# Two gate pieces of the next tile ahead of the down product, and VectorE's row rounding ahead of the residual sum

### What is the reference?

```python
def _L0_attn_ref(x, ...):
    k = jnp.einsum('bth,oh->bto', k_in, Wk)      # k_in, v_in, r_in mix x with the row before
    v = jnp.einsum('bth,oh->bto', v_in, Wv)
    r = jax.nn.sigmoid(jnp.einsum('bth,oh->bto', r_in, Wr))
    def step(carry, kv):
        num, den = carry
        k_t, v_t = kv
        e = jnp.exp(time_first + k_t)
        out_t = (num + e * v_t) / (den + e)
        ek = jnp.exp(k_t)
        return ((td * num + ek * v_t, td * den + ek), out_t)
    ...
    return jnp.einsum('bth,oh->bto', r * wkv, Wo) + bo

def _L0_ffn_ref(x, w_gate, w_up, w_down):
    gate = fp4_linear(x, w_gate)
    y = fp4_linear(x, w_up)
    h = jax.nn.silu(gate) * y
    return fp4_linear(h, w_down)

h = _layernorm(x, axis=-1) * (1 + ca) + sa
x = x + ga * _L0_attn_ref(h, ...)
h = _layernorm(x, axis=-1) * (1 + cb) + sb
x = x + gb * _L0_ffn_ref(h, ...)
```

### What does the change do?

On TensorE, pieces 0 and 1 of tile `g+1` are issued ahead of the down product of tile `g`, so that a step begins with pieces 2 and 3. Each of pieces 0 and 1 waits for the silu and the gated product that free its banks in the tile before. The r product moves from bank 0 to bank 4, which it shares with k, and waits until the exponential has read k. On VectorE, the gated products 0 and 1 stand together at the start of a step, the scaling of the down product's result (`fin`) comes after the first part of `q0`, and the second part of `qx` comes ahead of the last gated product. On GpSimd, the sum of residual and bias waits for `xq_v` of the next row in place of `hq_v` 8, and the first norm's factors move behind the scale parts. On ScalarE, silu 1, the squares, the first norm and the exponential change places. On SyncE, the transpose of `xT` stands ahead of the store.

```diff
--- before.py
+++ after.py
@@ -105,7 +105,7 @@
 
         bank = [ctx.enter_context(nc.psum_tensor(f"bank{i}", [P, 512], F32)) for i in range(8)]
         bank16 = [b[:, :].bitcast(F16) for b in bank]
-        ps_k, ps_v, ps_r, ps_o, ps_t = bank[4], bank[5], bank[0], bank[6], bank[7]
+        ps_k, ps_v, ps_r, ps_o, ps_t = bank[4], bank[5], bank[4], bank[6], bank[7]
 
         ps_inv = [ps_t[:, n * NBH:(n + 1) * NBH] for n in range(3)]
 
@@ -812,17 +812,17 @@
                                                        ).then_inc(ht_in[part], 16)
 
                     transposes(0, 0, 5)
+                    if runs(n):
+                        if runs(g):
+
+                            sp.wait_ge(gu_t, nth(sp, gu_t, g))
+                        sp.wait_ge(xq_v, nth(sp, xq_v, n))
+                        sp.dma_start_transpose(xT[:, :, :, :].rearrange("p a k n -> p (a k) n"),
+                                               hxl[:, :, :].rearrange("p a n -> p (a n)")).then_inc(xt_in, 16)
                     if runs(o):
                         sp.wait_ge(fin_p, nth(sp, fin_p, o))
                         sp.dma_start(tile_of(ot, o), x2[:, o[1] % 4, :]).then_inc(stored[o[1] % 4], 16)
                     transposes(1, 5, IC)
-                    if runs(n):
-                        if runs(g):
-
-                            sp.wait_ge(gu_t, nth(sp, gu_t, g))
-                        sp.wait_ge(xq_v, nth(sp, xq_v, n))
-                        sp.dma_start_transpose(xT[:, :, :, :].rearrange("p a k n -> p (a k) n"),
-                                               hxl[:, :, :].rearrange("p a n -> p (a n)")).then_inc(xt_in, 16)
                     if j in (-5, -4):
                         r = j + 5
                         sp.wait_ge(wd_v, wd_done(r, 4))
@@ -864,8 +864,6 @@
                         pool.wait_ge(rwh_s, nth(pool, rwh_s, p3))
                         nc.gpsimd.tensor_tensor(rw[:, cp, 1, oc:oc + 2, :], th[:, :, :], rw[:, cp, 0, oc:oc + 2, :],
                                                 ALU.subtract).then_inc(rwl_p, 1)
-                    if runs(q):
-                        ln1_factors(pool, q)
                     if runs(later(g, 5)):
                         low_inputs(later(g, 5), (0, 1, 2))
                     if fills(g):
@@ -878,10 +876,12 @@
                     if runs(n):
                         pool.wait_ge(xq_v, nth(pool, xq_v, n, 1))
                         scale_parts(pool, NB, 2, SQ, xq_p, lambda k: count(xq_p, n, k))
+                    if runs(q):
+                        ln1_factors(pool, q)
                     if runs(n2):
 
-                        if runs(g):
-                            pool.wait_ge(hq_v, nth(pool, hq_v, g, 8))
+                        if runs(n):
+                            pool.wait_ge(xq_v, nth(pool, xq_v, n))
                         pool.wait_ge(xr_in[n2[1] % 4], came(pool, n2, 4))
                         pool.wait_ge(tab_in, reg(pool, (t + (n2[1] // SEQ + 1)) * 16))
                         nc.gpsimd.tensor_tensor(x2[:, n2[1] % 4, :], x2[:, n2[1] % 4, :], tab[:, 0, :], ALU.add).then_inc(bias_p, 1)
@@ -943,6 +943,7 @@
                     n, n2, p3, p4, n5, q = (later(g, k) for k in (1, 2, 3, 4, 5, 6))
                     if runs(g):
                         silu(g, 0)
+                        silu(g, 1)
                     if runs(p3):
 
                         cp, oc = (p3[1] // 2) % 2, 2 * (p3[1] % 2)
@@ -950,30 +951,29 @@
                             act.wait_ge(o_t, nth(act, o_t, (t, 2 * (p3[1] // 2) - 3)))
                         act.wait_ge(wkv_v, nth(act, wkv_v, p3))
                         nc.scalar.copy(rw[:, cp, 0, oc:oc + 2, :], th[:, :, :]).then_inc(rwh_s, 1)
-                    if runs(g):
-                        silu(g, 1)
                     if runs(n5):
                         high_inputs(n5, (0, 1, 2))
                     if fills(g):
                         act.wait_ge(wd_v, wd_done(j + 5, 4))
                         square(down_sq, down_row).then_inc(wd_s, 1)
                     if runs(g):
+                        square_half(g, 0)
                         silu(g, 2)
-                        square_half(g, 0)
-                    if runs(q):
-                        ln1_normal(act, q)
                     if runs(n):
                         act.wait_ge(xq_v, nth(act, xq_v, n, 4))
                         square(sqx[:, :], hx[:, :]).then_inc(xq_s, 1)
                     if runs(g):
                         silu(g, 3)
-                        square_half(g, 1)
+                    if runs(q):
+                        ln1_normal(act, q)
                     if runs(p4):
 
                         if past(later(p4, -1)):
                             act.wait_ge(wkv_v, nth(act, wkv_v, later(p4, -1)))
                         act.wait_ge(kvr_t, nth(act, kvr_t, p4, 1))
                         nc.scalar.activation(ek[:, :, :], both(ps_k), ACT.Exp, scale=1.0 / (SX * SW)).then_inc(exp_s, 1)
+                    if runs(g):
+                        square_half(g, 1)
                     if runs(p4):
                         if past(later(p4, -1)):
                             act.wait_ge(rwl_p, nth(act, rwl_p, later(p4, -1)))
@@ -1025,16 +1025,9 @@
                         quantise(dve, k, hx[:, :], hx[:, :], sqx, NB, 2, hxl[:, 0, :], hxl[:, 1, :],
                                  xq_v, lambda k: count(xq_v, n, k), pairs=True, inv_ps=ps_inv[2], ready=lambda: dve.wait_ge(xq_p, nth(dve, xq_p, n)))
 
-                    if runs(o):
-
-                        dve.wait_ge(dn_t, nth(dve, dn_t, o))
-                        if past(later(o, -1)):
-                            dve.wait_ge(fin_p, nth(dve, fin_p, later(o, -1)))
-                        dve.wait_ge(gb_in, (t + (o[1] // SEQ + 1)) * 16)
-                        nc.vector.scalar_tensor_tensor(fin[:, :], ps_o[:, :], 1.0 / (SQ * SW), tab[:, 4, :],
-                                                       ALU.mult, ALU.mult).then_inc(fin_v, 1)
                     if runs(g):
                         gated(g, 0)
+                        gated(g, 1)
                     if runs(q):
                         ln1_stats(dve, q)
                     if runs(n5):
@@ -1042,13 +1035,20 @@
                     if fills(g):
                         quantise_down(j + 5)
                     if runs(g):
-                        gated(g, 1)
                         if runs(n5):
 
                             dve.wait_ge(hT_s, nth(dve, hT_s, n5))
                         dve.wait_ge(h2_v, nth(dve, h2_v, g, 2))
                         for k in range(1, 5):
                             q0(k)
+                    if runs(o):
+
+                        dve.wait_ge(dn_t, nth(dve, dn_t, o))
+                        if past(later(o, -1)):
+                            dve.wait_ge(fin_p, nth(dve, fin_p, later(o, -1)))
+                        dve.wait_ge(gb_in, (t + (o[1] // SEQ + 1)) * 16)
+                        nc.vector.scalar_tensor_tensor(fin[:, :], ps_o[:, :], 1.0 / (SQ * SW), tab[:, 4, :],
+                                                       ALU.mult, ALU.mult).then_inc(fin_v, 1)
                     if runs(n):
                         dve.wait_ge(aff_p, nth(dve, aff_p, n))
                         if runs(n5):
@@ -1057,15 +1057,24 @@
                             qx(k)
                     if runs(g):
                         dve.wait_ge(hq_s, nth(dve, hq_s, g, 1))
+                        gated(g, 2)
                         q0(5)
                         q0(6)
-                        gated(g, 2)
 
                         if past(later(g, -1)):
                             for s in ht_in:
                                 dve.wait_ge(s, nth(dve, s, later(g, -1)))
                         q0(7)
                         q0(8)
+                    if runs(n):
+                        dve.wait_ge(xq_s, nth(dve, xq_s, n))
+                        qx(5)
+                        qx(6)
+                        if past(later(n, -1)):
+                            dve.wait_ge(xt_in, nth(dve, xt_in, later(n, -1)))
+                        qx(7)
+                        qx(8)
+                    if runs(g):
                         gated(g, 3)
                         dve.wait_ge(h2_v, nth(dve, h2_v, g, 4))
                         for k in range(1, 5):
@@ -1089,14 +1098,6 @@
                             dve.wait_ge(o_p, nth(dve, o_p, later(n2, -1)))
                         nc.vector.bn_stats(st2[:, 0:6], x2[:, n2[1] % 4, :]).then_inc(o_v, 1)
                         aggregate(dve, st2, o_v, count(o_v, n2, 3))
-                    if runs(n):
-                        dve.wait_ge(xq_s, nth(dve, xq_s, n))
-                        qx(5)
-                        qx(6)
-                        if past(later(n, -1)):
-                            dve.wait_ge(xt_in, nth(dve, xt_in, later(n, -1)))
-                        qx(7)
-                        qx(8)
                     if runs(p4):
```

(55 more changed lines are left out.)

### What did one profiled run look like?

The page is one execution under the profiler, slowest core; times in us unless marked ns, Lnnn a source line. Parts: engine busy times, 40 slices in busy tenths (PEclk is TensorE's granted clock), DMA queues, the critical chain, the costliest instruction groups (busy, mean ns, idle before and its releaser), DMA issues.

```text
span 2316.2 us, 51017 instructions
## 1 busy us (share of the span) xinstructions
PE 2155.0 (93%) x14272; PEld 1404.5 (61%) x14272; DVE 2088.3 (90%) x3228; ACT 1334.2 (58%) x2786; POOL 1274.8 (55%) x1805
## 2 busy tenths in 40 slices
PE   5354799999999999999999999999999999999987
PEld 1243566666666666666666666666666666666643
DVE  6669899999999999999999999999999999999865
ACT  4466665666656665566656666566655666566211
POOL 5345555655566555665556555665556655565331
PEclk9567899999999999999999999999999999999998
DMA  6320122222222222222222222222222222222221
GB/s 190 119 74 10 45 62 54 69 57 64 63 49 72 59 64 63 64 56 61 63 55 68 57 64 63 67 59 55 62 63 64 57 60 63 71 56 48 53 48 44
DMA packets 302451, 146.84 MB, mean 63 GB/s; under 512 B 266929, under 2 KB 266929, under 8 KB 301113
## 3 DMA queue, kind: packets, MB, share of 16 engines
q1 hardware_dynamic: 297984, 143.28, 25.3%
q10 hardware_dynamic: 4160, 0.02, 0.1%
HBM read 63.47 MB, written 16.86 MB: 35 GB/s over the span
## 4 chain that ended last, share of the span: by engine, by line
PE 81%; DVE 5%; issue 4%; POOL 2%; ACT 1%; DMA 1%; DVEq 0%; SPq 0%; POOLq 0%; ACTq 0%
PE bank L1186 56%; PE bank L1283 18%; PE bank L1202 6%; PE bank L269 1%; POOL mixed L842 1%; DVE tq L358 1%; DVE amax L350 1%; DMA h2T<-h2l 1%; DVE h2l L365 0%; DVE nq L360 0%; DVE h L1134 0%; DVE h L356 0%; DVE bank L354 0%; ACT sq L370 0%; POOL rw L865 0%
## 5 line engine op out<-in xcount | busy, mean ns | idle before, releaser
L1186 PE MATMUL bank<-w_gu,xT 128*128 128x352 f16 x6144 | 929.1, 313 | 14.1 <-DMA xT<-hxl 10.6
L1186 PEld LDWEIGHTS bank<-w_gu,xT 128*128 128x128 f16 x6144 | 601.1, 98 | 341.1 <-DMA xT<-hxl 11.0
L1186 PE MATMUL bank<-mixed,w_pr 128*128 128x256 f16 x4608 | 516.4, 273 | 6.8 <-POOL mixed L842 6.8
L1186 PEld LDWEIGHTS bank<-mixed,w_pr 128*128 128x128 f16 x4608 | 452.2, 98 | 73.9 <-ACT mixed L927 7.1
L1283 PE MATMUL bank<-w_dn,h2T 128*128 128x512 f16 x2112 | 475.6, 384 | 20.7 <-DMA h2T<-h2l 15.5
L1283 PEld LDWEIGHTS bank<-w_dn,h2T 128*128 128x128 f16 x2112 | 207.8, 99 | 264.9 <-DMA h2T<-h2l 19.3
L934 ACT ACTIVATE sg<-bank 128x352 f32<-128x352 f32 x256 | 118.5, 463 | 323.9 <-PE bank L1186 323.3
L292 ACT ACTIVATE before<-bank,a_before 128x128 f32<-128x128 f32 x768 | 274.7, 480 | 16.2 <-ACT before L285 12.8
L420 POOL TENSOR_SCALAR st<-st 128x1 f32<-128x1 f32 x128 | 122.2, 955 | 283.6 <-DVE st L416 280.0
L292 ACT ACTIVATE mixed<-bank,a_now 128x128 f32<-128x128 f32 x768 | 278.1, 549 | 0.0
L370 ACT ACTIVATE sq<-h 128x704 bf16<-128x704 f32 x128 | 100.7, 787 | 274.5 <-DVE h L356 274.3
(11 more groups left out here) (118 smaller groups left out, 3091.9 us busy)
## 6 DMA issues: line engine op xcount, KB each, us to landing
xa<-in_L_attn_x_dram SPq DMA_DIRECT2D x64, 256.0 KB, 2.7
x<-in_L_attn_x_dram SPq DMA_DIRECT2D x64, 256.0 KB, 2.8
out_dram<-x SPq DMA_DIRECT2D x64, 256.0 KB, 2.0
tab<-mod_dram SPq DMA_DIRECT2D x8, 1024.0 KB, 4.6
h2T<-h2l SPq DMA_TRANSPOSE x256, 2.7
x<-in_L_wmod_dram SPq DMA_DIRECT2D x3, 1024.0 KB, 5.2
mixed<-in_L_wmod_dram SPq DMA_DIRECT2D x3, 1024.0 KB, 5.9
tab<-in_L_ffn_w_gate_dram SPq DMA_DIRECT2D x11, 256.0 KB, 4.7
```

What stands on the lines that cost most here:

```text
L1186: last = nc.tensor.matmul(out, left[k][a], right[k][b], start=(k == 0 and i == 0), stop=(k == n - 1 and i == 2))
```

### What were the times without the change?

| | |
|---|---|
| median of 3 runs | 2320.36 us (2319.1 to 2321.88) |
| the profiled execution's own time | 2318.02 us |
| its span in the profile | 2316.2 us |
| TensorE matmul busy | 2155.0 us, 93% |
| VectorE busy | 2088.3 us, 90% |
| ScalarE busy | 1334.2 us, 58% |
| GpSimd busy | 1274.8 us, 55% |
| mean granted TensorE clock | 0.964 |
| chain that ended last | TensorE 81%, VectorE 5%, issue 4% |

### What happened to the run time?

New time over old: 1.0163, so slower.

| | before | after |
|---|---|---|
| median | 2319.73 us (2318.92 to 2321.88, 4 runs) | 2355.99 us (2349.81 to 2363.18, 4 runs) |
| ratio of after to before | | 1.0163, 95% interval 1.0146 to 1.018 |
| span of the profiled execution | 2316.2 us | 2352.2 us |

What follows compares the result with a forecast made beforehand. TensorE was taken to bound the steady part at 32.33 us a tile. From 2320.4 us, 12 us of tail gain was subtracted and 3 us of boundary waiting added, giving 2311.4 us, range 2303 to 2325 us.

Steps and rivals of the forecast that it cites:

- a tail 12 us shorter: Last four tiles: gate pieces fill idle time before the down products, net of new waits; estimated gain 12 us.
- loop boundaries 3 us longer: At each of seven loop boundaries TensorE waits 0.4 us, 3 us in all, added to the time.
- The steady tile: The 55 or so steady tiles: TensorE bounds them at 32.33 us each, and they can't get shorter.
- the ring of VectorE, GpSimd and ScalarE: Steady tiles: ring exceeds 32.33 us by 0.3 us, pacing 56 tiles; 17 us more, 2328 us; chance of slower 0.22.
- VectorE's lateness: Loop boundaries: first gated piece ended only 2 us before TensorE needs it; 0.4 us of TensorE waiting expected at each.
- idle time in front of the last down products: 20.7 us in all, nearly all in the last four tiles; three down products get 7.2 us of work in front.
- new waits of 2 to 4 us: Tail, three steps: moved gate pieces wait for the next row's transposed tile, about 11 us after piece two starts.

### Why was the prediction wrong?

The change was forecast to bring the kernel from 2320.4 to 2311.4 us, by a tail 12 us shorter and loop boundaries 3 us longer. It took 2355.99 us, ratio 1.0163. The cause of the loss is in two places that have little to do with the steady tiles. Filling the pipeline takes 20.5 us longer, because the first norm's factors come late on GpSimd and the r product shares a bank with k. The six places where the loop branches back take 20.5 us longer, 12.6 us of it because the change moved the loop's start in TensorE's instruction stream. The last tiles give back 5.0 us.

**The steady tile: right.** The forecast said that TensorE bounds it and that it can't get shorter. It takes 32.33 us before and after. The fear that the ring of VectorE, GpSimd and ScalarE would become longer than that did not come true. In the changed kernel VectorE's first two gated products of a step end 1.4 us before TensorE starts on the banks they free (23.41 + 0.95 us against 25.76 us, all after 1000 us), and the normalised row starts 2.6 us after the statistics, where it started 5.4 us after them before:

```profile
1013.57 0.18 DVE L416 BATCH_NORM_AGGREGATE st<-st 128x2 f32<-128x6 f32 x1
...
1016.32 0.93 ACT L991 ACTIVATE hx<-x,st 128x512 f32<-128x512 f32 x1
...
1023.41 0.95 DVE L1135 SCALAR_TENSOR_TENSOR h<-bank,sg 128x352 f32<-128x352 f32 x2
...
1025.76 7.32 PE L1187 MATMUL bank<-w_gu,xT 128*128 128x352 f16 x48
```

**The head: left out of the sum.** The forecast priced neither the r product's new wait, for the exponential that frees the bank it now shares with k, nor the move of the first norm's factors on GpSimd. Neither costs anything in a steady tile, and the sum had no term at all for the time in which the pipeline fills. While the pipeline fills, VectorE rounds a row of down weights in each step and GpSimd makes its scales, and the factors now stand behind that work. So the normalised row is late, behind it the exponential, behind that the r product (one wait of 18.5 us), and behind that the transpose from which the next step's inputs come. With the factors alone put back the kernel took 2330.55 us; with the r product alone in a bank of its own during the fill it took 2336.94 us. It takes both parts to close the ring. With the factors back, the shared bank alone did no harm: TensorE still waited 20.3 us for the exponential, yet the fill was 1.8 us shorter than before the change. With the banks apart, the late factors alone cost 4.0 us of the 20.5.

**The loop boundaries: 20.5 us where 3 us were forecast.** The forecast took VectorE's lateness as the only cost of a boundary and put it at 0.4 us, seven times; the loop branches back six times. Two costs are there:

- 12.6 us come from where the loop starts in TensorE's instruction stream, which the change moved from instruction 2412 to 2511. Two matmuls go through after the branch, and the next come 3.0 to 3.5 us after the branch's end, about as long as the branch itself; then the granted clock is low (0.50 from 1126 to 1128 us at the boundary looked at). With 24 idle instructions ahead of the loop in the changed kernel, this went at all six boundaries and the kernel took 2345.06 us in place of 2355.99. With 99 in the kernel before, which put its loop at 2511 too, the unchanged kernel rose from 2318.15 to 2345.52 us. That the place of the loop's start is the cause is shown by these two. The record of the branch itself takes 3.3 to 3.8 us in the changed kernel where it is taken, and 0.08 us where the loop is left. Why a stall about as long follows it is not shown: no record says what TensorE waits for there. The matmuls that go through before it, two in the changed kernel and one in the moved kernel before, whose first step has one wait more, fit one place in the stream: both counts end eight instructions on from 2511.
- 7.9 us are left with the loop's start moved: about 1.3 us at each of the six boundaries. VectorE has no work for 2.4 to 2.8 us at its entry into its own loop, and its first instructions are now the ones that TensorE's first piece in the loop waits for (0.9 to 1.8 us). Before, TensorE had two pieces to do at that point, which did not wait for it. This is the effect that the forecast meant, and put at 0.4 us.

That VectorE's entry was the whole cause was refuted: with the two gated products ahead of the loop's end, TensorE's wait for VectorE was gone and the kernel took 2356.07 us, as the changed one with 2355.99.

**The tail: 5.0 us where 12 us were forecast.** The forecast filled the idle time in front of the last down products with gate pieces and expected new waits of 2 to 4 us in each of three steps. These waits came to 12.3 us, and 12 us of gain does not follow from the forecast's own terms either: 15.6 us filled, less three waits of 2 to 4 us, leaves 3.6 to 9.6 us. TensorE's timeline of the kernel before, the down products of tiles 60, 61 and 62:

```profile
2209.92 5.10 PE L1283 MATMUL bank<-w_dn,h2T 128*128 128x512 f16 x15 [2.57 <-DVE ekv L1077]
2216.65 4.06 PE L1283 MATMUL bank<-w_dn,h2T 128*128 128x512 f16 x18 [1.63 <-DMA h2T<-h2l]
...
2240.18 5.10 PE L1283 MATMUL bank<-w_dn,h2T 128*128 128x512 f16 x15 [2.57 <-DVE ekv L1077]
2246.92 4.06 PE L1283 MATMUL bank<-w_dn,h2T 128*128 128x512 f16 x18 [1.64 <-DMA h2T<-h2l]
...
2271.23 5.53 PE L1283 MATMUL bank<-w_dn,h2T 128*128 128x512 f16 x15 [5.93 <-DMA h2T<-h2l]
2278.03 4.06 PE L1283 MATMUL bank<-w_dn,h2T 128*128 128x512 f16 x18 [1.27 <-DMA h2T<-h2l]
```

In the changed kernel these waits, 15.6 us together, gave way to waits of the gate pieces for the transposed row (the row at 2294.97 is pieces 2 and 3 of tile 62):

```profile
2251.55 9.01 PE L1187 MATMUL bank<-w_gu,xT 128*128 128x352 f16 x48 [3.25 <-DMA xT<-hxl]
...
2280.68 7.33 PE L1187 MATMUL bank<-w_gu,xT 128*128 128x352 f16 x48 [3.25 <-DMA xT<-hxl]
...
2294.97 7.32 PE L1187 MATMUL bank<-w_gu,xT 128*128 128x352 f16 x48
2308.14 9.94 PE L1187 MATMUL bank<-w_gu,xT 128*128 128x352 f16 x48 [5.84 <-DMA xT<-hxl]
...
2336.75 5.10 PE L1286 MATMUL bank<-w_dn,h2T 128*128 128x512 f16 x15 [4.39 <-DMA h2T<-h2l]
2343.54 4.06 PE L1286 MATMUL bank<-w_dn,h2T 128*128 128x512 f16 x18 [1.70 <-DMA h2T<-h2l]
```

These are 3.25 + 3.25 + 5.84 = 12.3 us in place of 15.6 us, and the last tile waits 6.1 us in place of 5.0 us. The next tile's transposed row is there 13.2 us after piece 2 starts (2294.97 to 2308.14, and the same in the two steps before), where the forecast had 11 us, and the last of the three steps has no output projection to fill that time. So one wait became another: 18.4 us of idle time in the tail where there were 20.6 us. The other 2.8 us of the gain come from matmuls that run slower behind a wait (behind the one of 4.32 us before, the granted clock is 0.50 from 2300 to 2306 us, and behind the one of 5.84 us after, 0.50 from 2308 to 2312 us). Before, all four down products did (9.2 to 10.2 us, where one without a wait takes 7.29 us); in the changed kernel it is the last one (9.2 us) and two groups of gate pieces (9.01 and 9.94 us in place of 7.32).

With the factors put back and the loop's start moved, which leaves the new order of TensorE and VectorE as it is, the kernel took 2318.92 us, ratio 1.0004 (0.9994 to 1.0013). By its profiled execution the new order then gives 3.4 us while the pipeline fills and 6.8 us over the last tiles and takes 9.2 us in the loop (1.4 to 1.8 us at each boundary against before's 0.4 to 1.1, and 0.7 to 0.9 us in one tile ahead of it), a net gain of 1.0 us that the times cannot tell from none. The loss comes from one group of instructions moved on GpSimd together with a shared bank, and, for the larger part of the boundaries, from where the loop's start came to lie.

### What carries over to other kernels?

Judge a moved instruction in the steps where the pipeline fills and at the loop's end, not only in the steady tile; a reordering that is free in the one can close a ring in the other (here 32.33 us a tile before and after, and 20.5 us more for the fill). When a kernel with a hardware loop changes by a few instructions ahead of the loop, look at the first matmuls behind the branch: a stall there with nothing before it but "issue" (here 1.3 to 2.3 us) may be a matter of the loop's place, and idle instructions ahead of the loop (here 24 and 99) tell it from the change itself. Before counting idle time as a gain, ask what the work put into it waits for.

### What did the runs show of the hardware?

- The record of the branch back in TensorE's queue (the loop's line) took 3.3 to 3.8 us in the changed kernel and 3.5 to 4.5 us in the kernel before, and 0.08 us where the loop is left and the branch is not taken. VectorE's record is mostly 63 ns, and then it was without work for 2.5 to 3.1 us in the changed kernel and 2.5 us in the kernel before. In the kernel before, a branch of 3.5 or 3.6 us was hidden behind TensorE's down product, and one of 4.0 to 4.5 us left it idle for 0.4 to 0.95 us.
- The same kernel, with the same work, took 2318.15 us with its loop at instruction 2412 and 2345.52 us with 99 idle instructions ahead of it, 1.1% more; in the profiled executions 25.7 us of it are in the tiles at the loop's six boundaries.
- A wait of 20.3 us in the list of waits can be worth nothing: with the factors put back TensorE waited this long for the exponential while the pipeline filled, and the head was 258.7 us, where it was 260.5 us before the change.
